# A third buffer set for ternary weight batches, with the subtraction on GpSimd

## What was changed

A third set of batch buffers is allocated, and the buffers go round three sets. QUANTISE comes two slots after SCALE instead of one, KEEP one after that. The subtraction of the weights moves from VectorE to GpSimd (`step_off`), with one semaphore for each step in place of the shared `q_step`. The CAST slots of batches 12 to 15 change from 18, 22, 26, 28 to 15, 19, 26, 27. In iteration -2, from `hm` 12 on, TensorE turns a batch behind the first half of that step's attention matmuls instead of ahead of them.

```diff
-        q_w = [batch(h2b, 0), batch(h2b, 1)]
-        q_m = [batch(as_bf16(hid), 0), batch(as_bf16(hid), 1)]
-        q_s = [batch(as_bf16(hb), 0), sb("q_s1", [P, 3 * 512], bf16)[:, :]]
+        q_more = sb("q_more", [P, 4, 3 * 512], bf16)
+        q_w = [batch(h2b, 0), batch(h2b, 1), q_more[:, 0, :]]
+        q_m = [batch(as_bf16(hid), 0), batch(as_bf16(hid), 1), q_more[:, 1, :]]
+        q_s = [batch(as_bf16(hb), 0), q_more[:, 2, :], q_more[:, 3, :]]
+        NB = 3
...
-        PREP_SLOT = (0, 1, 2, 3, 5, 6, 8, 9, 11, 12, 13, 14, 18, 22, 26, 28)
-        CAST, SCALE, QUANTISE, KEEP = range(4)
+        PREP_SLOT = (0, 1, 2, 3, 5, 6, 8, 9, 11, 12, 13, 14, 15, 19, 26, 27)
+        CAST, SCALE, QUANTISE, KEEP = 0, 1, 3, 4
...
 # TensorE, iteration
                     h = prep_of(i, hm, QUANTISE)
-                    if h is not None and not a2:
+                    late = a2 or hm >= 12
+                    if h is not None and not late:
                         prep(h)
...
                         gates(0)
                         gates(1)
+                    if h is not None and late and not a2:
+                        prep(h)
...
 # ScalarE, prep
-                if h >= 2:
-                    act.wait_ge(sg["tern_turned"], 3 * (h - 1))
+                if h >= NB:
+                    act.wait_ge(sg["tern_turned"], 3 * (h - NB + 1))
...
 # VectorE, quantise
-                dve.wait_ge(sg["q_step"], 3 * h + 2)
+                dve.wait_ge(sg["q_masked"], h + 1)
                 dve.wait_ge(sg["signed_made"], h + 1)
-                V.tensor_tensor(q_s[p], q_s[p], q_m[p], ALU.mult).then_inc(sg["q_step"], 1)
-                dve.wait_ge(sg["q_step"], 3 * h + 3)
-                V.tensor_tensor(q_m[p], q_s[p], q_w[p], ALU.subtract).then_inc(sg["tern_made"], 1)
+                V.tensor_tensor(q_s[p], q_s[p], q_m[p], ALU.mult).then_inc(sg["q_signed"], 1)
...
 # GpSimd
+            def step_off(h):
+
+                p = h % NB
+                pool.wait_ge(sg["q_signed"], h + 1)
+                G.tensor_tensor(q_m[p], q_s[p], q_w[p], ALU.subtract).then_inc(sg["tern_made"], 1)
...
                     h = prep_of(i, hm, SCALE)
                     if h is not None:
                         prep(h)
+                    h = prep_of(i, hm, QUANTISE)
+                    if h is not None:
+                        step_off(h)
```

More of the change, by code:

```diff
@@ L119, in adaln_block @@
         h2b = h2[:, :, :, :].rearrange("p a k t -> p (a k t)").bitcast(bf16)
-        q_w = [batch(h2b, 0), batch(h2b, 1)]
-        q_m = [batch(as_bf16(hid), 0), batch(as_bf16(hid), 1)]
-        q_s = [batch(as_bf16(hb), 0), sb("q_s1", [P, 3 * 512], bf16)[:, :]]
+        q_more = sb("q_more", [P, 4, 3 * 512], bf16)
[3 more added lines that the diff above has]
+        NB = 3
         NQ = 3 * NGRP
-        q_sum = sb("q_sum", [P, 2, NQ], f32)
+        q_sum = sb("q_sum", [P, NB, NQ], f32)
         q_sc = sb("q_sc", [P, HM, NQ], bf16)
@@ L156, in adaln_block @@
             "exp_made", "sp_step", "sp_made", "brow_done", "brow_kept", "row_made", "raw_cast", "raw_sign", "raw_abs",
-            "q_step", "scale_made", "signed_made", "tern_made", "tern_turned", "tern_kept", "row_step",
+            "q_summed", "q_masked", "q_signed", "scale_made", "signed_made", "tern_made", "tern_turned", "tern_kept", "row_step",
             "z1_ready", "t1_done", "t1_free", "h1_hi", "h1_lo", "win_done", "win_free", "xs_hi", "xs_lo",
@@ L363, in prep @@
                     for k in range(KD):
-                        for n, src in enumerate((q_w[h % 2], q_m[h % 2])):
+                        for n, src in enumerate((q_w[h % NB], q_m[h % NB])):
                             last = mm(Y[t % NT][:, k * P:(k + 1) * P], src[:, part * 512 + k * P:part * 512 + (k + 1) * P],
@@ L568, in prep @@
             def prep(h):
-                if h >= 2:
-                    act.wait_ge(sg["tern_turned"], 3 * (h - 1))
+                if h >= NB:
+                    act.wait_ge(sg["tern_turned"], 3 * (h - NB + 1))
                 for t in range(3 * h, 3 * h + 3):
                     act.wait_ge(sg[f"raw_in{t % 4}"], 16 * (t // 4 + 1))
-                    A(q_w[h % 2][:, t % 3 * 512:(t % 3 + 1) * 512], raw[:, t % 4, :], ACT.Copy).then_inc(sg["raw_cast"], 1)
+                    A(q_w[h % NB][:, t % 3 * 512:(t % 3 + 1) * 512], raw[:, t % 4, :], ACT.Copy).then_inc(sg["raw_cast"], 1)
                 act.wait_ge(sg["raw_cast"], 3 * h + 3)
-                A(q_m[h % 2], q_w[h % 2], ACT.Abs, scale=2.0).then_inc(sg["raw_abs"], 1)
-                A(q_s[h % 2], q_w[h % 2], ACT.Sign).then_inc(sg["raw_sign"], 1)
+                A(q_m[h % NB], q_w[h % NB], ACT.Abs, scale=2.0).then_inc(sg["raw_abs"], 1)
+                A(q_s[h % NB], q_w[h % NB], ACT.Sign).then_inc(sg["raw_sign"], 1)
             def keep(h):
@@ L882, in prep @@
             def prep(h):
-                p = h % 2
+                p = h % NB
                 grp = lambda v: v.rearrange("p (n g) -> p n g", g=GROUP)
                 dve.wait_ge(sg["raw_abs"], h + 1)
-                V.tensor_reduce(q_sum[:, p, :], grp(q_m[p]), AX.X, ALU.add).then_inc(sg["q_step"], 1)
-                dve.wait_ge(sg["q_step"], 3 * h + 1)
+                V.tensor_reduce(q_sum[:, p, :], grp(q_m[p]), AX.X, ALU.add).then_inc(sg["q_summed"], 1)
+                dve.wait_ge(sg["q_summed"], h + 1)
                 V.tensor_scalar(q_sc[:, h, :], q_sum[:, p, :], 0.5 / GROUP, 1e-8, ALU.mult, ALU.max)\
@@ L894, in prep @@
                 V.tensor_tensor(grp(q_m[p]), grp(q_m[p]), q_sc[:, h, :].unsqueeze(2).to_broadcast([P, NQ, GROUP]),
-                                ALU.is_gt).then_inc(sg["q_step"], 1)
+                                ALU.is_gt).then_inc(sg["q_masked"], 1)
             def quantise(h):
-                p = h % 2
-                dve.wait_ge(sg["q_step"], 3 * h + 2)
+                p = h % NB
+                dve.wait_ge(sg["q_masked"], h + 1)
                 dve.wait_ge(sg["signed_made"], h + 1)
-                V.tensor_tensor(q_s[p], q_s[p], q_m[p], ALU.mult).then_inc(sg["q_step"], 1)
-                dve.wait_ge(sg["q_step"], 3 * h + 3)
-                V.tensor_tensor(q_m[p], q_s[p], q_w[p], ALU.subtract).then_inc(sg["tern_made"], 1)
+                V.tensor_tensor(q_s[p], q_s[p], q_m[p], ALU.mult).then_inc(sg["q_signed"], 1)
             def find_peaks():
```

## The program it belongs to

```python
w = w_fp32.astype(jnp.bfloat16)
w_g = w.reshape(-1, g)                                   # g = 64
scale = jnp.clip(jnp.mean(jnp.abs(w_g), axis=-1, keepdims=True), 1e-08, None)
q = jnp.clip(jnp.round(w_g / scale), -1, 1)
w_hat = (q * scale).reshape(w.shape)
return w + jax.lax.stop_gradient(w_hat - w)              # w_gate_up (4096, 512), w_proj (512, 2048)
...
gu = jnp.einsum('bsd,hd->bsh', x, wq_gu); gate, up = jnp.split(gu, 2, axis=-1)
hn = rms_norm(jax.nn.silu(gate) * up)
return jnp.einsum('bsh,dh->bsd', hn, wq_p)
```

## The kernel as it stood

| | us |
|---|---|
| median of 3 runs | 2049.26 (2048.27 to 2051.1) |
| the profiled execution's own time | 2052.3 |
| its span in the trace | 2050.6 |
| TensorE busy | 1888.5 (92%) |
| VectorE busy | 1571.7 (77%) |
| ScalarE busy | 1116.5 (54%) |
| GpSimd busy | 427.4 (21%) |
| mean granted TensorE clock | 0.956 of full speed |

### Its profile

One profiled execution on the slowest core, in us unless ns is written; L12 is line 12 of the kernel. 1 busy time (PEld: TensorE's weight loads), 2 busy tenths in 40 slices (PEclk: granted clock), 3 DMA queues, 4 the chain that ended last, 5 costly groups with the idle time before them and its releaser, 6 DMA issues.

```text
span 2050.6 us, 27033 instructions
## 1 busy us (share of the span) xinstructions
PE 1888.5 (92%) x9062; PEld 905.6 (44%) x9062; DVE 1571.7 (77%) x2465; ACT 1116.5 (54%) x1754; POOL 427.4 (21%) x441
## 2 busy tenths in 40 slices
PE   6551689999999999999999999999999999999996
PEld 4431334444444444444444444444444444444442
DVE  6859888786969697877879696968778796969532
ACT  5674474737465564747374745546473737455431
POOL 3322302121212122121211111222212111212211
PEclk8665799999999999999999999999999999999998
DMA  6421022332333242423324232424242232323233
GB/s 208 159 67 31 31 62 62 92 63 72 74 87 66 69 91 52 100 54 94 69 63 80 82 72 69 85 54 100 51 100 63 70 73 82 72 61 73 62 73 51
DMA packets 74344, 155.84 MB, mean 76 GB/s; under 512 B 8769, under 2 KB 16961, under 8 KB 74306
## 3 DMA queue, kind: packets, MB, share of 16 engines
q0 software_dynamic: 27136, 83.90, 21.4%
q1 hardware_dynamic: 47170, 71.46, 10.2%
HBM read 54.67 MB, written 33.55 MB: 43 GB/s over the span
## 4 chain that ended last, share of the span: by engine, by line
PE 79%; ACT 5%; DVE 2%; issue 2%; POOL 0%; DMA 0%; ACTq 0%; POOLq 0%; DVEq 0%
PE PG L460 20%; PE PU L460 20%; PE Y L470 20%; PE PX L323 9%; PE PX L400 8%; ACT ev L599 3%; PE PX L374 1%; ACT ra L641 1%; PE PX L482 1%; ACT rb L643 1%; DVE rfg L1096 0%; DMA hid<-sqr 0%; ACT sqr L717 0%; POOL hid L1314 0%; DVE q_sum L887 0%
## 5 line engine op out<-in xcount | busy, mean ns | idle before, releaser
L460 PE MATMUL PG<-h,wgu 128*128 128x512 f16 x2048 | 491.7, 380 | 0.4 <-ACT hid L707 0.4
L460 PE MATMUL PU<-h,wgu 128*128 128x512 f16 x2048 | 485.2, 380 | 2.5 <-DVE wgu L960 2.0
L470 PE MATMUL Y<-wpr,hr 128*128 128x512 bf16 x2048 | 486.4, 380 | 0.0
L714 ACT ACTIVATE hr<-hb 128x512 f16<-128x512 f32 x256 | 160.5, 627 | 360.5 <-DVE hb L1150 360.2
L707 ACT ACTIVATE hid<-PG 128x512 f32<-128x512 f32 x256 | 151.7, 592 | 360.1 <-PE PG L460 359.8
L460 PEld LDWEIGHTS PG<-h,wgu 128*128 128x128 bf16 x2048 | 196.8, 98 | 249.9 <-DVE h L1009 23.8
L460 PEld LDWEIGHTS PU<-h,wgu 128*128 128x128 bf16 x2048 | 200.6, 98 | 239.4 <-DVE wgu L960 2.9
L470 PEld LDWEIGHTS Y<-wpr,hr 128*128 128x128 f16 x2048 | 199.8, 99 | 237.9 <-DVE ev L1173 7.4
L1150 DVE TENSOR_TENSOR hb<-PU,hid 128x512 f32<-128x512 f32 x256 | 175.5, 686 | 143.5 <-PE PU L460 140.9
L1305 POOL TENSOR_TENSOR tick<-tick 128x1 f32<-128x1 f32 x128 | 65.6, 512 | 916.8 <-ACT sqr L717 813.6
L1155 DVE TENSOR_TENSOR hr<-hb,hr 128x512 f16<-128x512 f32 x256 | 174.9, 683 | 47.1 <-ACT hr L714 47.1
(11 more groups left out here) (184 smaller groups left out, 2422.9 us busy)
## 6 DMA issues: line engine op xcount, KB each, us to landing
hid<-sqr POOLq DMA_DIRECT2D x128, 512.0 KB, 4.5
z<-in_L_attn_x_dram SPq DMA_DIRECT2D x32, 512.0 KB, 4.1
x1n<-in_L_attn_x_dram SPq DMA_DIRECT2D x32, 512.0 KB, 4.0
out_dram<-x1n SPq DMA_DIRECT2D x32, 512.0 KB, 2.8
sqr<-in_L_ffn_w_gate_up_dram SPq DMA_DIRECT2D x32, 256.0 KB, 3.7
out_dram<-yb POOLq DMA_DIRECT2D x16, 512.0 KB, 5.6
out_dram<-ev POOLq DMA_DIRECT2D x16, 512.0 KB, 7.4
sqr<-in_L_ffn_w_proj_dram SPq DMA_DIRECT2D x16, 256.0 KB, 3.0
```

The lines of the kernel that those rows point to most:

```text
L460: last = mm(bank[:, :], wgu[:, k, up * H + hm * P:up * H + (hm + 1) * P], h2[:, p, k, :], start=k == p == 0, stop=k == KD - 1 and p == 1)
L470: last = mm(Y[j][:, :], hr[:, hm % 4, p, j * P:(j + 1) * P], wpr[:, hm, :], start=hm == p == 0, stop=hm == HM - 1 and p == 1)
L714: A(hr[:, hm % 4, 0, :], hb[:, hm % 2, :], ACT.Copy).then_inc(sg["hid_hi"], 1)
```

## A guess before measuring

With TensorE's long loop untouched, VectorE was taken as nearest to a limit in the first 260 us. Savings of 8 + 6 - 1.7 + 2.6 - 2, about 13 us, gave 2036 us, range 2023 to 2048 us.

## On the chip

The kernel now needs 2.5% more time.

The changed kernel takes 2102.64 us, median of 5 runs (2100.53 to 2104.03), against 2048.59 us of the kernel before beside it: a ratio of 1.0251, with a 95% interval of 1.0239 to 1.0263. The change costs 54 us.

A forecast was written before the change was run, and what follows sets the result against it.

The forecast's parts named there:

- VectorE, busy 16.91 of 20 us, limited the part: First 260 us: VectorE nearest to a limit, 16.91 of 20 us busy at 80 to 100 us; 15.3 us of subtractions leave it.
- the longer chain of a batch is spread over three sets instead of two: Weight batches in the first 260 us: the lengthened chain of each batch spreads over three buffer sets in place of two.
- 8.5 us a batch: GpSimd in the first part: product of 4.26 us plus subtraction of 4 us, on an engine idle for most of it.
- 8 us would go up to 150 us: From the start to 150 us: 8 us saved, though not all of the change shortens the path there.
- 6 us in the dense stretch behind it: Dense stretch after 150 us: three or four subtractions and one wait go, about 6 us saved.
- GpSimd's subtraction at about 4 us: Each of sixteen subtractions on GpSimd: estimated 4 us, from its product over the same 1,536 columns, 4.26 us.
- 10.6 us of waiting for the signed product would close: VectorE's 10.6 us of standing before the signed product should largely close, as the third set gives GpSimd's product another slot.
- the last batch's scaling costs 1.7 us: Last batch's scaling, now ahead of the attention output: 1.66 and 1.76 us in place of a 1.9 us quantising, 1.7 us lost.
- batch 14's turns, 2.56 us, leave the path: Ahead of the input product: batch 14's turns, 2.56 us, leave the path, counted as 2.6 us saved.
- the very end costs about 2 us: At the very end of the first part: batch 15's slower subtraction on GpSimd costs about 2 us.
- The way to the other side: GpSimd slows VectorE's short two-byte products or itself; first part grows 8 us, to 2057 us; slower by over 0.2%: chance 0.12.

## Afterwards

### Why the prediction was wrong

The change was forecast 13 us faster, 2036 us, and came out 54 us slower, 2102.64 us. The main cause is the place of the subtraction in GpSimd's program: it stands behind the product of a later batch, and that product needs the next cast, which needs the turn behind the subtraction of the batch before. Where batches stand in consecutive slots, each slot became one serial loop: 16.2 us from one batch's product to the next. With the subtraction put ahead of the product and nothing else changed these are 8.4 us, and the kernel took 2068.77 us, 16.8 us over the kernel before beside it (2052.02 us), so that 37 of the 54 us come back. Point by point:

- **That VectorE, busy 16.91 of 20 us, limited the part.** It was the busiest engine, but a busy share of 85% in a chain of waits is no limit that less work relieves. In the changed kernel it is busy 11.09 of 20 us at 80 to 100 us, and the first up product, the first matmul that needs all weights and their gain, starts 52.4 us later.
- **That the longer chain of a batch is spread over three sets instead of two.** This step failed. QUANTISE moved one slot later together with the third set, so where batches stand in consecutive slots a cast still waits for the turn that stands in its own slot, as with two sets; and the subtraction's wait behind the later batch's product closed the loop. It was costed as work on an engine that stands idle (8.5 us a batch, though 4.26 and 4 make 8.3), without asking what its program puts in front of it. With two sets, the old slots and the subtraction alone moved the kernel took 2107.36 us; with all of the change but the subtraction, 2053.46 us, the same as the kernel before. With a fourth set and the order as changed it took 2088.31 us.
- **That 8 us would go up to 150 us, and 6 us in the dense stretch behind it.** The first tanh of the attention branch starts at 175.26 us instead of 145.47, so 29.8 us were lost there; from it to the second layer norm's root on GpSimd it takes 125.6 us instead of 107.8, another 17.9 us lost.
- **GpSimd's subtraction at about 4 us.** Nearly right: 3.08 us by itself, 3.2 to 3.7 us on average.
- **That 10.6 us of waiting for the signed product would close.** The wait closed (idle 0.0), but the products by the mask then overlap GpSimd's work and take 26.7 us in all instead of 15.2. With the subtraction on VectorE and three sets they take 25.2 us: the wait was turned into slower operations.
- **That the last batch's scaling costs 1.7 us.** It stands in the chain as foreseen, 1.67 and 1.76 us in place of 1.9 us; these two alone make 1.5 us, and the 0.19 us scale between them, which also stands there, makes it 1.7.
- **That batch 14's turns, 2.56 us, leave the path.** They left it, but the input product behind them took 13.33 us instead of 10.47; the granted clock in the 20 us stretch in which it starts was 0.70 of full speed instead of 0.91. Nothing was won.
- **That the very end costs about 2 us.** From the second layer norm's root to the first up product it takes 28.1 us instead of 23.3. With the rest of the change and the subtraction on VectorE it takes 25.8, with it on GpSimd but ahead of the product 26.3, and with the subtraction alone moved 23.9. So 2.5 us of the 4.8 came with the rest of the change and about 0.5 us with the subtraction itself; the other 1.8 us lie where the input product ends, 5.6 us behind that root in the changed kernel and 3.8 us with the order swapped.
- **The way to the other side.** GpSimd slowing VectorE's short operations was named, at 8 us. It is real: up to the first up product VectorE is busy 238.97 us instead of 212.84, though sixteen of its 299 instructions are gone. Its price may be larger: with the order swapped, moving the subtraction from GpSimd back to VectorE is worth another 15 us (2068.77 against 2053.46), and sixteen subtractions on GpSimd for which nobody waits cost 18 us (2071.07 against 2053.46). How much of this is VectorE standing, and how much GpSimd's products coming later behind the subtractions, was not separated. The larger loss was not among the cases weighed.

That VectorE stands while GpSimd works could have been read before. In the trace of the kernel before (timeline: start, us, engine, line) a 128x4 operation that takes 0.15 us at its neighbour's place lasted 2.71 us and ended with GpSimd's product, at 224.34 (220.06 + 4.26 = 224.32):

```profile
220.06 4.26 POOL L1291 TENSOR_TENSOR hb<-hb,q_sc 128x1536 bf16<-128x1536 bf16 x1 [18.12 <-DVE q_sc L889]
...
221.63 2.71 DVE L979 TENSOR_TENSOR lnt<-st 128x4 f32<-128x4 f32 x1
224.26 0.15 DVE L980 TENSOR_TENSOR lnt<-st 128x4 f32<-128x4 f32 x1
```

The Trainium skill, "SBUF — State Buffer", section "SBUF: two separate sides", describes this as an exclusive lock: VectorE and GpSimd share one pair of SBUF ports, the one that starts first keeps it for the whole instruction, and the other blocks; it counts VectorE's operations with two SBUF inputs and its fast modes among those that need the pair. The trace agrees, with the 2.71 us here and the 3.50 us of the product by the mask in the changed kernel.

### What to carry to other kernels

Before work is moved to an idle engine, read what its program puts ahead of it: an instruction that waits for a later batch, in front of one that frees a buffer for that batch, makes a loop that no busy share shows. The test is cheap: swap the two, and count start to start of one operation over batches (16.2 us here, 8.4 with the two swapped). More buffers help only if the wait that they loosen moves to an earlier slot, and other work in program order behind the same step (here TensorE's set-up products) may keep the tie. Work moved between VectorE and GpSimd is not off VectorE: sixteen subtractions of 0.96 us on VectorE cost 15 us more when done on GpSimd, even in the better order.

### What the runs showed of the hardware

VectorE's operations were held until a GpSimd operation ended, and not merely slowed: a product by the mask of 0.95 us lasted 3.50 us, and a 128x24 `q_sc` of 0.18 us lasted 1.50 us, each ending with GpSimd's operation or one operation's length behind it. GpSimd is held as well: its subtraction takes 3.08 us by itself and 3.79 us where VectorE's product got in between. In the kernel before with the subtraction alone moved, one subtraction on GpSimd lasted 9.67 us (from 252.95) while VectorE ran six two-input 128x1024 operations of 1.21 us one after the other. VectorE's sums (`q_sum`) kept their length: in the kernel with the order swapped all sixteen took 1.74 to 1.75 us, also the one that began at 84.04 while GpSimd subtracted from 82.21 to 86.02.
